# Biases folded into a contraction row, branch weights applied at eviction, and new engine lists in a 16-image transformer kernel

### Which function is being tuned?

```python
h = patches(x) + conv_b + pos_table[pos_ids]
h = norm(h + quad_attn(h) @ w_proj + b_proj)                       # "A0"
y = h; y = y + softmax_attn(ln(y)) @ out_w.T + out_b                # "A1"
y = y + gelu(y @ w1 + b1) @ w2 + b2                                 # "M"
m = ln(y); y = y + sum(comb[e] * (gelu(m @ ew1[e] + eb1[e]) @ ew2[e] + eb2[e]) for e in range(4))
h = norm(h + y)                                                     # "E0".."E3"
h = norm(h + single_head_attn(h, Wq, Wk, Wv, bv))                   # "A2"
x = h; x = x + branches(attn(ln(x)) @ w_proj + b_proj)              # "A3"
x = x + branches(gelu(ln(x) @ fc1 + b1) @ fc2 + b2)                 # "F", "V1", "V2"
out = norm(h + x)
# branches: as is for images 0-7; for images 8-15
# sum over i of gumbel[i] * branch with 192 / (1, 2, 3) channels kept
```

### What does the change do?

Five things change. (1) The biases of the four attention projections go in as a 97th contraction row: the token side has a row of ones, the weight side a bias row; GpSimd's residual additions for A0 to A3 are gone, and VectorE adds the projection to H directly. (2) The branch weights of F, V1 and V2 (images 8 to 15) are no longer multiplied into the hidden values but at the read of the second product's PSUM. (3) The scaled x (inputs of A1, the experts, A3 and F) is written whole by ScalarE alone, and VectorE makes both parts of it (a copy for the upper, a subtraction for the lower). (4) The position rows get conv_b in a list item of their own ("cp"), ahead of the products; the first half's patches are read when two of three tiles are there; half of the lower part of the first qkv weights moves from GpSimd to VectorE ("ql"). (5) All lists are new. IDLE sums to 60 instead of 66. The diff, of the lists only the first lines:

```diff
-BROWS = ["conv_b", "A0_bp", "A1_bp", "mlp_b2", "A2_bv", "A3_bp", "fc2_b"]
+BROWS = ["conv_b", "mlp_b2", "fc2_b"]
...
-    ("c", 0), ("x", 0, 0), ("k", 0, 0), ("q", 0, 0), ("vt", 0, 0), ("c", 1), ("S", 0, 0, 0), ("S", 0, 0, 1),
+    ("c", 0), ("x", 0, 0), ("k", 0, 0), ("q", 0, 0), ("c", 1), ("S", 0, 0, 0), ("S", 0, 0, 1), ("x", 0, 1),
...
-    ("qs", 0), ("c", 0), ("x", 0, 0), ("cs",), ("k", 0, 0), ("c", 1), ("x", 0, 1), ("W", 0, 0, 0), ("k", 0, 1),
+    ("cp", 0), ("qs", 0), ("c", 0), ("ql",), ("x", 0, 0), ("cs",), ("cp", 1), ("k", 0, 0), ("ws", 0, 0, 0), ("c", 1),
...
-BOTH_X = [x for x in SPLIT_X if x[0] in (1, 3, 5, 6)]
+SCALED_X = [x for x in SPLIT_X if x[0] in (1, 3, 5, 6)]
+PLAIN_X = [x for x in SPLIT_X if x[0] in (0, 2)]
...
 SECOND_BANKS = {s: 2 * s[2] for s in SECOND_NO}
 SECOND_BANKS["s", "V1", 1] = 0
-RESIDUAL_AT = {("vt", 0, 0): ("A0", 0), ("c", 1): ("A0", 1)}
+RESIDUAL_AT = {}
 for _b in range(2):
-    RESIDUAL_AT[("nh", "a", _b)] = ("A1", _b)
     RESIDUAL_AT[("p", 1, _b)] = ("M", _b)
     RESIDUAL_AT[("n", "ln2", _b)] = ("E", _b)
-    RESIDUAL_AT[("n", "b", _b)] = ("A2", _b)
-    RESIDUAL_AT[("nh", "c", _b)] = ("A3", _b)
     RESIDUAL_AT[("n", "n2", _b)] = ("F", _b)
 RESIDUAL_NO = {RESIDUAL_AT[p]: i for i, p in enumerate([p for p in POOL_ORDER if p in RESIDUAL_AT])}
...
-        proj_sb = {a: sb(f"proj{a}_sb", [HALF, 2, DIM]) for a in range(4)}
-        proj3s_sb = sb("proj3s_sb", [HALF, 2, DIM])
+        proj_sb = {a: sb(f"proj{a}_sb", [HALF + 1, 2, DIM]) for a in range(4)}
+        proj3s_sb = sb("proj3s_sb", [HALF + 1, 2, DIM])
...
-        KT = sb("KT", [HALF, 2, TOKENS])
+        with_ones = sb("KT", [HALF + 1, 2, TOKENS])
+        KT = with_ones[0:HALF]
...
                         else:
                             last = mm_split(g[:, t, :], [p[:, t, k, :] for p in patch_parts],
                                             [p[:, k, :] for p in conv_parts], k == 0, k == PATCH_K - 1)
+                    if b == 0 and t == BTILES - 2:
+                        last.then_inc(first_patches, 1)
                 last.then_inc(full, 1)
             def tokens_to_channels(k, b):
...
                     w = proj3s_sb
                     pe.wait_ge(eff, 4)
                 pe.wait_ge(loaded[f"proj{a}"], 16)
+                if (a, b) == (0, 0):
+                    pe.wait_ge(bias_row, 1)
                 claim(turn)
                 wait_emptied(pe, ("z2", b) if a == 2 else ("O", a, b))
                 g = gslots(turn, TILE, BTILES)
                 for t in range(BTILES):
                     at = b * BLOCK + t * TILE
                     for k in range(2):
-                        last = mm(g[:, t, :], OT[:, k, at:at + TILE], w[:, k, 0:DIM], start=(k == 0), stop=(k == 1))
+                        n = HALF + 1 - k
+                        last = mm(g[:, t, :], with_ones[0:n, k, at:at + TILE], w[0:n, k, 0:DIM], start=(k == 0), stop=(k == 1))
                     if t > 0:
                         last.then_inc(projected if t == 1 else full, 1)
...
                 whole, upper = XT[:, :, bc(b)], XH[:, :, bc(b)]
                 if (k, b) == (1, 0):
                     act.wait_ge(loaded["gcols"], 16)
-                if k in GAINS and (k, b) not in BOTH_X:
+                if k in GAINS:
+                    gain, shift = GAINS[k][b]
                     for a in range(2):
-                        gain, shift = GAINS[k][b]
-                        A(whole[:, a, :], g[:, a, :], ACT.Identity, bias=gcol(shift, a), scale=gcol(gain, a)).then_inc(act_step, 1)
-                        act_steps[0] += 1
-                    act.wait_ge(act_step, act_steps[0])
+                        A(whole[:, a, :], g[:, a, :], ACT.Identity, bias=gcol(shift, a), scale=gcol(gain, a)).then_inc(xs_whole, 1)
+                    return
                 for a, rows in ((0, slice(0, 128)), (1, slice(REST, 128))):
-                    if (k, b) in BOTH_X:
-                        gain, shift = GAINS[k][b]
-                        if a == 1:
-                            act.wait_ge(xs_sum, 2 * BOTH_X.index((k, b)) + 1)
-                        A(upper[rows, a, :], g[rows, a, :], ACT.Identity, bias=gcol(shift, a)[rows, :],
-                          scale=gcol(gain, a)[rows, :]).then_inc(xs_hi, 1)
-                    else:
-                        src = whole if k in GAINS else g
-                        A(upper[rows, a, :], src[rows, a, :], ACT.Copy).then_inc(xs_hi, 1)
+                    A(upper[rows, a, :], g[rows, a, :], ACT.Copy).then_inc(xs_hi, 1)
             def value_channels(a, b):
...
                 if i == 0:
                     wait_hid_free(act, rnd, b)
                 dst = hid[HID_AT[rnd, b]][0][:, 2 * i:2 * i + 2, :]
-                if (rnd, b) in BRANCH:
-                    j = BRANCH[rnd, b]
-                    A(dst, tmp, ACT.Identity, bias=0.0, scale=gum[:, j:j + 1]).then_inc(hid_hi, 1)
-                else:
-                    A(dst, tmp, ACT.Copy).then_inc(hid_hi, 1)
+                A(dst, tmp, ACT.Copy).then_inc(hid_hi, 1)
             def qkv_upper(a, half):
...
                 if norm in NORM_OF.values():
                     turn = ("p", {n: a for a, n in NORM_OF.items()}[norm], b)
                     wait_full(dve, turn)
-                    out_of(turn, v.tensor_tensor(Y[:, t, :], gslots(turn, TILE, BTILES)[:, 2, :], RB[:, t, :], ALU.add))
+                    out_of(turn, v.tensor_tensor(Y[:, t, :], gslots(turn, TILE, BTILES)[:, 2, :], H[:, t, :], ALU.add))
                     wait_emptied(dve, turn)
                     row_statistics(Y, [t])
                 else:
...
                     dve.wait_ge(rstd, RSTD_NO[norm, b] + 2)
                 normalise_tiles(dst, src, i, [first + 2])
-            def patch_rows(b):
+            def position_rows(b):
                 dve.wait_ge(loaded[f"pos{b}"], 16)
                 if b == 0:
                     dve.wait_ge(loaded["conv_b"], 16)
                 link(v.tensor_tensor(pos_sb[:, bt(b), :], pos_sb[:, bt(b), :],
                                      conv_b[:].unsqueeze(1).broadcast_to([TILE, BTILES, DIM]), ALU.add))
+
+            def patch_rows(b):
+
+                g = gslots(("c", b), TILE, BTILES)
+                lo = 0
+                if b == 0:
+                    lo = BTILES - 1
+                    dve.wait_ge(first_patches, 1)
+                    v.tensor_tensor(H[:, 0:lo, :], g[:, 0:lo, :], pos_sb[:, 0:lo, :], ALU.add).then_inc(dve_step, 1)
+                    steps[0] += 1
                 wait_full(dve, ("c", b))
-                out_of(("c", b), v.tensor_tensor(H[:, bt(b), :], gslots(("c", b), TILE, BTILES), pos_sb[:, bt(b), :], ALU.add))
+                at = slice(b * BTILES + lo, (b + 1) * BTILES)
+                out_of(("c", b), v.tensor_tensor(H[:, at, :], g[:, lo:BTILES, :], pos_sb[:, at, :], ALU.add))
             def lower_part(k, b):
-                i = SPLIT_X.index((k, b))
                 turn = ("x", k, b)
                 whole, upper, lower = XT[:, :, bc(b)], XH[:, :, bc(b)], XL[:, bc(b)]
                 g = gbanks(turn, 128, BLOCK)
-                if (k, b) in BOTH_X:
-                    wait_full(dve, turn)
-                    if (k, b) == (1, 0):
-                        dve.wait_ge(loaded["gcols"], 16)
-                    gain, shift = GAINS[k][b]
-                    for a in (1, 0):
-                        if a == 0:
-                            dve.wait_ge(xs_hi, 2 * i + 1)
-                        v.tensor_scalar(whole[:, a, :], g[:, a, :], gcol(gain, a), gcol(shift, a), ALU.mult,
-                                        ALU.add).then_inc(xs_sum, 1)
-                    wait_emptied(dve, turn)
-                src = g if k not in GAINS else whole
-                dve.wait_ge(xs_hi, 2 * i + (1 if k not in GAINS else 2))
-                v.tensor_tensor(lower, src[:, 0, :], upper[:, 0, :].bitcast(F32), ALU.subtract).then_inc(xs_lo, 1)
-                if k not in GAINS:
-                    dve.wait_ge(xs_hi, 2 * i + 2)
-                v.tensor_tensor(upper[0:REST, 1, :], src[REST:128, 1, :], upper[REST:128, 1, :].bitcast(F32),
-                                ALU.subtract).then_inc(xs_lo, 1)
+                for a, rows in ((0, slice(0, 128)), (1, slice(REST, 128))):
+                    if k in GAINS:
+                        dve.wait_ge(xs_whole, 2 * SCALED_X.index((k, b)) + a + 1)
+                        link(v.tensor_copy(upper[rows, a, :], whole[rows, a, :]))
+                    else:
+                        dve.wait_ge(xs_hi, 2 * PLAIN_X.index((k, b)) + a + 1)
+                    src = whole if k in GAINS else g
+                    v.tensor_tensor(lower if a == 0 else upper[0:REST, 1, :], src[rows, a, :], upper[rows, a, :].bitcast(F32),
+                                    ALU.subtract).then_inc(xs_lo, 1)
             def qkv_upper():
...
                 turn = ("p", a, b)
                 g = gslots(turn, TILE, BTILES)
                 first = b * BTILES
```

(120 more changed lines are left out.)

### What does the profiler show before the change?

One profiled execution on the slowest core, in us unless ns is written; L12 is line 12 of the kernel. 1 busy time (PEld: TensorE's weight loads), 2 busy tenths in 40 slices (PEclk: granted clock), 3 DMA queues, 4 the chain that ended last, 5 costly groups with the idle time before them and its releaser, 6 DMA issues.

```text
span 303.1 us, 6662 instructions
## 1 busy us (share of the span) xinstructions
PE 284.0 (94%) x2668; PEld 255.6 (84%) x2668; DVE 209.9 (69%) x474; ACT 167.8 (55%) x332; POOL 65.5 (22%) x69
## 2 busy tenths in 40 slices
PE   8799999989999999999999999989998999999991
PEld 5797987868788889999999999788887878898991
DVE  2594568788867495893624836748897998476985
ACT  1367874347877367374857550841476548716420
POOL 0365802150230210400000000304116045010401
PEclk9999999988999999999999999999999999999997
DMA  6990003000301103114030402202000000000001
GB/s 208 363 333 1 2 3 107 0 0 2 117 34 45 63 1 94 66 16 168 2 104 12 137 37 80 58 4 58 2 0 2 0 2 1 2 2 0 2 26 32
DMA packets 6926, 16.59 MB, mean 55 GB/s; under 512 B 1165, under 2 KB 3889, under 8 KB 6897
## 3 DMA queue, kind: packets, MB, share of 16 engines
q1 hardware_dynamic: 5840, 15.05, 15.3%
q10 hardware_dynamic: 1056, 1.13, 1.4%
HBM read 15.29 MB, written 0.88 MB: 53 GB/s over the span
## 4 chain that ended last, share of the span: by engine, by line
PE 75%; DVE 13%; issue 5%; ACT 5%; POOL 1%; POOLq 0%; DVEq 0%; ACTq 0%
PE R L555 7%; PE R L556 6%; PE R L557 6%; PE G L562 5%; PE G L566 4%; PE G L564 4%; PE G L563 4%; PE G L565 4%; PE R L714 4%; PE R L680 4%; PE G L650 4%; PE G L630 3%; PE G L662 2%; PE G L544 2%; PE R L695 2%
## 5 line engine op out<-in xcount | busy, mean ns | idle before, releaser
L1015 ACT ACTIVATE hid_tmp<-G,hcols_sb 128x288 f32<-128x288 f32 x84 | 37.1, 494 | 33.6 <-PE G L566 25.1
L555 PE MATMUL R<-w_parts,hid_hi 128*96 128x192 f32 x216 | 54.7, 253 | 0.1
L556 PE MATMUL R<-w_parts,hid_hi 128*96 128x192 f32 x216 | 54.4, 252 | 0.0
L557 PE MATMUL R<-w_parts,hid_lo 128*96 128x192 f32 x216 | 54.3, 252 | 0.0
L1525 POOL TENSOR_TENSOR rs<-shifted_var,mhalf 96x2 f32<-96x2 f32 (+2 forms) x24 | 17.6, 733 | 149.0 <-DVE shifted_var L1143 148.9
L1296 DVE TENSOR_TENSOR hid_lo<-hid_tmp,hid_hi 128x576 fp32r<-128x576 f32 x33 | 25.1, 771 | 16.8 <-ACT hid_hi L1027 16.8
L555 PEld LDWEIGHTS R<-w_parts,hid_hi 128*96 128x96 f32 x216 | 34.8, 161 | 0.7 <-issue 0.7
L557 PEld LDWEIGHTS R<-w_parts,hid_lo 128*96 128x96 f32 x216 | 34.9, 162 | 0.0
L556 PEld LDWEIGHTS R<-w_parts,hid_hi 128*96 128x96 f32 x216 | 34.9, 162 | 0.0
L1027 ACT ACTIVATE hid_hi<-hid_tmp 128x576 fp32r<-128x576 f32 x33 | 22.6, 685 | 3.1 <-PE R L557 2.1
L1302 DVE TENSOR_TENSOR w_parts<-raw_w,w_parts 128x768 fp32r<-128x768 f32 (+1 forms) x24 | 19.8, 851 | 5.9 <-ACT w_parts L1044 5.8
(11 more groups left out here) (181 smaller groups left out, 716.7 us busy)
## 6 DMA issues: line engine op xcount, KB each, us to landing
raw_w<-in_ew SPq DMA_DIRECT2D x4, 768.0 KB, 4.3
raw_w<-in_ew SPq DMA_DIRECT2D x4, 576.0 KB, 4.6
keys<-in_x SPq DMA_DIRECT2D x3, 288.0 KB, 5.2
keys<-in_x SPq DMA_DIRECT2D x1, 864.0 KB, 10.5
raw_w<-in_mw SPq DMA_DIRECT2D x1, 768.0 KB, 14.8
raw_w<-in_fw SPq DMA_DIRECT2D x1, 768.0 KB, 4.7
brows_sb<-in_brows SPq DMA_DIRECT2D x1, 675.5 KB, 12.3
values<-in_conv_w ACTq DMA_DIRECT2D x2, 288.0 KB, 4.6
```

The lines of the kernel that those rows point to most:

```text
L555: mm(o, w[0], m[0], start=start, stop=False)
L556: mm(o, w[0], m[1], start=False, stop=False)
L557: return mm(o, w[1], m[0], start=False, stop=stop)
L1015: out_of(turn, A(tmp[:, u, :], gbanks(turn, 128, BLOCK)[:, u, :], ACT.Gelu, bias=hcols_sb[:, bias, 2 * i + u:2 * i + u + 1]))
```

### What were the times without the change?

| what | value |
|---|---|
| three timed runs | 304.07, 304.40, 305.99 us |
| profiled execution, its time | 304.99 us |
| its span | 303.1 us |
| TensorE busy | 284.0 us (94%), 2668 products |
| VectorE busy | 209.9 us (69%), 474 instructions |
| ScalarE busy | 167.8 us (55%), 332 instructions |
| GpSimd busy | 65.5 us (22%), 69 instructions |
| chain that ended last | TensorE 75%, VectorE 13%, issue 5%, ScalarE 5%, GpSimd 1% |
| TensorE's largest wait for VectorE | 1.9 us, for "H" at line 1192 |
| granted TensorE clock, mean | 0.987 |
| products at line 544 (nothing reads them) | 132 |

### What happened to the run time?

The edit cost 1.2% of the run time.

The changed kernel takes 308.78 us (median of 4 runs, 308.25 to 309.45) where the kernel before takes 305.07 us (4 runs): ratio 1.0123, 95% interval 1.0078 to 1.0169. It is slower by 3.7 us, and outside the predicted range.

What follows compares the result with a forecast made beforehand. The prediction took TensorE to bound the kernel, busy 284.0 of 303.1 us. Its terms summed as 304.4 - 1.2 - 1.6 - 1.0 - 0.2 - 0.5 = 299.9 us, forecast as 300.0 us, range 296.0 to 304.5.

Steps and rivals of the forecast that it cites:

- the start: Before H: conv_b moves ahead of the products, and part of the second operation overlaps the third tile's product; 1.2 us gained.
- the split of x: At each scaled x, a copy replaces one of two successive writes: 0.4 us per x, in about four of eight, 1.6 us.
- the last layer: Branch pieces paced by VectorE get cheaper, six saving near 2.5 us of VectorE, weighted reads giving some back: 1.0 us gained.
- GpSimd's additions: Eight additions of about 1.66 us leave GpSimd, but TensorE shows no wait for them: 0.2 us gained.
- the lists: The new lists, the open term, follow from shorter VectorE work: 0.5 us gained.
- the 97th row adds no columns: In TensorE's products: none of the real work goes away and the row adds no columns, so the change can only gain.
- The rival it named: In each attention, a reordered list makes TensorE wait once per half, some 0.5 us in eight places: 305.5 us; slower, chance 0.10.
- a copy: At each scaled x, a copy of 288 columns costs about 0.2 us and partly hides behind ScalarE.
- the argument that TensorE shows no wait for them: For GpSimd's eight removed additions: TensorE shows no wait for them, so removing them counts only 0.2 us.
- the forecast 0.4: In the last layer's branch pieces on VectorE: a copy takes about 0.4 us where the piece took 0.70.
- the plain subtraction: In the last layer's branch pieces on VectorE: about 0.8 us where the piece took 0.93.

### Why was the prediction wrong?

The prediction was 300.0 us, by gains of 1.2 us at the start, 1.6 at the split of x, 1.0 in the last layer, 0.2 from GpSimd's additions and 0.5 from the lists. The measured time is 308.78 us. The main cause is one that the sum has no term for: loads of 97 rows, which cost 9.1 us and outweigh the 5.6 us that the change gains without them.

- **What set the outcome.** The projection weights, now with a bias row, are loaded as 97 rows, and such a transfer goes at the share of one of the sixteen DMA engines: from 20 to 22 us the DMA share is 0.06 and the rate 25 GB/s, where the kernel before has 1.03 and 390 GB/s. Two of them stand ahead of the first MLP weights in the queue, which land at 31.35 us; ScalarE read them at 21.13 us before. VectorE's and ScalarE's lists have the first piece of those weights in front of work of the first attention, so ScalarE stands still for 11.9 us, VectorE for 9.6 and TensorE for 9.1. Shown both ways: with the same bytes loaded as 96 rows and 1 row the changed kernel takes 299.69 us, and the kernel before with 97-row transfers alone takes 316.66 instead of 305.26. The Trainium skill states the rule ("DMA: Bandwidth & Descriptors", "Why a DMA increments its semaphore by 16 and not by 1"): a transfer uses the largest number of engines up to 16 that divides the size of the slowest dimension on both of its sides. The traces agree: 97 rows gave one engine's share, 96 and 112 rows the full rate.
- **The step that failed.** The prediction argued that the 97th row adds no columns to TensorE's work, so that the change can only gain. The first is true; the second does not follow. The row was priced as arithmetic, at nothing, and not as a transfer; the sum had no term for a load, and the load cost 9.1 us. The rival it named (TensorE waiting for VectorE once per half in each attention, 305.5 us) was not what happened either: the loss is one wait of 9.1 us and the slow clock behind it.
- **Two conditions were needed.** A slow load, and an item in an in-order list that waits for it ahead of other work. With the 97-row transfers kept and the weight piece moved behind the first half's attention in both lists, the kernel takes 299.19 us. A slow load with nothing in order behind it costs nothing. The new lists were not specially bad: the old ones lose 11.4 us to the same transfers, the new ones 9.1 (308.78 - 299.69).
- **The clock added to it.** While TensorE stood still, the granted clock fell from 1.00 to 0.50 (1.2 GHz instead of 2.4), and it stayed there until after 38 us although work went on from 34.13 us. The windows of TensorE alone (us, busy, clock, DMA share, GB/s):

```profile
26.00:28.00 2.00, 0.00 (x0) 0.00 (x0) 0.00 (x0) 0.00 (x0) 0.00 (x0) 1.00 0.47 130
```

```profile
32.00:34.00 2.00, 0.00 (x0) 0.50 0.06 23
34.00:36.00 2.00, 1.87 (x10) 0.50 0.07 25
36.00:38.00 2.00, 2.00 (x11) 0.50 0.07 25
...
40.00:42.00 2.00, 2.00 (x23) 1.00 0.00 0
```

(The first line is from the view of all engines, and TensorE's busy time is its first number after the length.) H's transposes start 9.3 us later than with fast loads (34.13 against 24.86 us). The products behind them then start 0.24 us apart instead of 0.13, and the one at 39.05 us, where the clock is back, is 11.1 us late (27.94). So the slow clock cost 1.8 us, and from there to the first MLP product (98.4 against 87.4 us, 11.0) nothing is added. The spans differ by 9.5 us only, since the kernel with fast loads lost about 1.5 us to a clock of 0.50 near its end, from 282 to 286 us, in the execution that was profiled; with slow loads and the weight piece moved back there was no such stretch, and a span of 296.4 instead of 297.9 us with the last full-width MLP product at the same 269.5.

- **What the forecast had right.** With the loads at full rate the change is worth 5.6 us (305.26 to 299.69; 4.4 were forecast), so the sum was near, but partly by luck, since its terms were off. For the first half the start gave nothing instead of 1.2 us: H was ready 0.5 us earlier (its transposes begin at 12.72 instead of 13.26 us), but ScalarE was then still waiting for another load, the bias columns. ScalarE, in the changed kernel with its bias rows loaded apart:

```profile
13.96 0.20 ACT L1060 ACTIVATE idle<-const_sb 128x1 f32<-128x1 f32 x1 [5.15 <-DMA cols_sb<-in_cols]
14.07 0.82 ACT L934 ACTIVATE XT_hi<-G 128x288 fp32r<-128x288 f32 x2
```

Before, that load was in at 13.71 us, and ScalarE wrote the upper part at 13.98, behind the transposes. So the wait for the load took the gain, and the first products start at 15.65 us instead of 15.58. The second half's H, though, came 1.3 us earlier (23.43 instead of 24.69), and by the first MLP product 4.7 us were gained (87.4 against 92.1), with a stretch of slow clock in the kernel before, from 66 to 70 us, among them. Putting the old split of x back cost 2.3 us where 1.6 was forecast, which is no difference beyond the noise; a copy took 0.31 us, not the 0.2 of the prediction. GpSimd's additions and its key mask's place were worth 2.4 us together, where 0.2 was forecast for the additions: the argument that TensorE shows no wait for them looked at who waited for GpSimd, and not at what its work does to VectorE's. For the six additions behind the first attention it held (about 0.2 us). In the last layer five of six copies took 0.45 us, near the forecast 0.4, and one, beside GpSimd, 1.68, so that the mean is 0.66 (they replace a scaling of 0.70); the plain subtraction took 0.78 instead of 0.93. What the branch weights at eviction give by themselves, and the lists, was not tried apart.

### What carries over to other kernels?

When a tile grows by a row, price the transfer as well as the arithmetic: look at the row count of every load (97 rows went at the share of one engine of sixteen, 96 with the last row apart and 112 at the full rate; other counts were not tried), and split it or pad it as these two did. A list item that waits for a load belongs behind work that does not need it; a late load stops everything that an engine has listed after it (299.19 us with the item moved back, 308.78 without). Before calling a difference between two traces an effect of the change, look at the granted clock there: of the 3.3 us by which the last layer's products came later with the old split of x, 1.6 arose under a clock of 0.50. And before counting a gain at the start of a kernel, look whether the next engine on the path waits for a load that lands later anyway.

### What did the runs show of the hardware that was not expected?

A queue behind a transfer of 97 rows stalls already at the issue: SyncE needed 7.81 us for the next one, and 9.69 in the kernel before with 97 rows, against 0.50 with 96 rows. A longer issue is no sign of it by itself: a later one took 2.23 us in the kernel before and 2.56 with 112 rows.

The granted clock fell to 0.50 also where TensorE had hardly stood still: in the kernel before, from 68 to 70 us, behind waits of 0.75 and 0.29 us; in the changed kernel with its bias rows loaded apart, from 284 to 286 us, behind one of 0.24 us at 281.4. Why it fell there stays open.

VectorE's operations on SBUF stretch while GpSimd works: the same addition of 96 x 576 took 0.75 us alone and 2.19 us beside a GpSimd key mask. In the last layer of the changed kernel with its bias rows loaded apart, one copy and one subtraction ran beside GpSimd's additions (VectorE, then GpSimd):

```profile
272.56 1.68 DVE L1292 TENSOR_TENSOR hid_lo<-hid_tmp,hid_hi 128x576 fp32r<-128x576 f32 x1 [0.74 <-ACT hid_hi L1026]
274.16 1.68 DVE L1289 CAST hid_hi<-hid_tmp 128x576 fp32r<-128x576 f32 x1
275.87 0.76 DVE L1292 TENSOR_TENSOR hid_lo<-hid_tmp,hid_hi 128x576 fp32r<-128x576 f32 x1
276.55 0.45 DVE L1289 CAST hid_hi<-hid_tmp 128x576 fp32r<-128x576 f32 x1
```

```profile
272.20 1.41 POOL L1492 TENSOR_TENSOR RB<-Y,H 96x576 f32<-96x576 f32 x1
273.69 1.82 POOL L1492 TENSOR_TENSOR RB<-RB,browss 96x576 f32<-96x576 f32 x1
```

The copy takes 1.68 us there and 0.45 once GpSimd is done. The Trainium skill ("SBUF — State Buffer", "SBUF: two separate sides") says that VectorE and GpSimd share one pair of ports, which an operation of the one holds as a whole while the other waits, and that on VectorE's side this concerns operations with two inputs in SBUF, or in a two-port mode. These durations agree with it, and so does an addition with one input in PSUM, the H of the kernel before at 12.36 us: it took 0.75 us with GpSimd busy from 11.84 to 14.81.
